# Routed expert tiles: the token rows turned by VectorE's block transpose in place of TensorE

**Profile.** How to read it: one execution, slowest core, us unless ns; L and a number is a source line. 1 busy time by engine, 2 the same in 40 slices (tenths; PEclk the granted TensorE clock), 3 DMA queues, 4 the chain that set the end, 5 groups by cost and what they waited for, 6 DMA issues and landing times.

```text
span 873.8 us, 21106 instructions
## 1 busy us (share of the span) xinstructions
PE 804.0 (92%) x6394; PEld 652.1 (75%) x6395; DVE 534.4 (61%) x1574; ACT 500.3 (57%) x1333; POOL 468.8 (54%) x617
## 2 busy tenths in 40 slices
PE   6989789889998999998999888998899999999995
PEld 3666579766877888876777655555899999999963
DVE  3788647838126888888777998584333333333326
ACT  2466465344427888888888764211555556555524
POOL 4988346500035556534555543777765555555545
PEclk9999999999999999999999999999999999999998
DMA  9610011100049999992411100756466565565546
GB/s 329 202 67 12 13 56 44 31 7 19 25 146 310 285 317 324 283 277 103 162 38 38 38 32 27 277 191 230 117 113 103 96 96 92 91 97 98 94 95 231
DMA packets 86787, 113.63 MB, mean 130 GB/s; under 512 B 8240, under 2 KB 77744, under 8 KB 86192
## 3 DMA queue, kind: packets, MB, share of 16 engines
q1 hardware_dynamic: 71536, 90.62, 34.5%
q0 software_dynamic: 14448, 19.34, 13.5%
q10 hardware_dynamic: 720, 2.63, 0.8%
HBM read 48.53 MB, written 64.05 MB: 129 GB/s over the span
## 4 chain that ended last, share of the span: by engine, by line
PE 60%; DVE 11%; POOL 10%; ACT 8%; issue 7%; DMA 2%; DVEq 0%; SPq 0%; ACTq 0%; POOLq 0%
PE bank L1045 42%; POOL grid L949 7%; PE bank L1530 5%; ACT arena L1887 3%; PE bank L1058 3%; PE bank L1503 3%; PE bank L1540 2%; DMA const<-in_const 1%; ACT arena L1898 1%; PE bank L1398 1%; DVE arena L2021 1%; DVE arena L2433 1%; PE bank L1167 1%; ACT arena L1670 1%; PE bank L1232 1%
## 5 line engine op out<-in xcount | busy, mean ns | idle before, releaser
L1045 PE MATMUL bank<-arena 128*128 128x256 f32 (+5 forms) x964 | 269.4, 415 | 13.2 <-ACT arena L1681 8.4
L1045 PEld LDWEIGHTS bank<-arena 128*128 128x128 f32 (+1 forms) x964 | 168.5, 191 | 72.0 <-issue 39.0
L1005 POOL DMA_INDIRECT ys<-arena x79 | 122.6, 1552 | 95.9 <-DVE arena L2552 73.2
L1045 PEld LDWEIGHTS bank<-arena,rows 128*128 128x128 f32 x1264 | 153.5, 192 | 9.0 <-ACT arena L1926 3.5
L1045 PE MATMUL bank<-arena,rows 128*128 128x128 f32 x1264 | 155.8, 276 | 2.8 <-ACT arena L1926 2.8
L1887 ACT ACTIVATE arena<-bank,arena 128x128 f32<-128x128 f32 x384 | 113.7, 420 | 5.7 <-DVE arena L2433 5.6
L1936 ACT COPY rows<-arena 128x1024 f32 x79 | 82.6, 1046 | 32.5 <-issue 32.5
L2541 DVE TENSOR_TENSOR arena<-arena,bank 128x256 f32<-128x256 f32 x79 | 33.3, 422 | 104.0 <-ACT arena L1921 103.9
L1898 ACT COPY arena<-bank 128x512 f32<-128x512 f32 x128 | 79.7, 623 | 21.1 <-PE bank L1530 20.2
L1530 PE MATMUL bank<-const,arena 128*128 128x128 f32 x512 | 80.5, 280 | 12.1 <-ACT arena L1898 9.4
L856 POOL TENSOR_TENSOR lr<-mv,const 128x1 f32<-128x1 f32 x48 | 9.1, 190 | 135.5 <-DVE mv L1973 135.4
(11 more groups left out here) (294 smaller groups left out, 1438.8 us busy)
## 6 DMA issues: line engine op xcount, KB each, us to landing
grid<-arena SPq DMA_DIRECT2D x1, 37264.0 KB, 135.6
arena<-in_f_w SPq DMA_DIRECT2D x18, 768.0 KB, 6.6
arena<-grid SPq DMA_DIRECT2D x79, 137.0 KB, 2.6
arena<-ys SPq DMA_DIRECT2D x8, 512.0 KB, 7.5
inT<-in_ctxT SPq DMA_DIRECT2D x30, 128.0 KB, 2.1
X<-in_x SPq DMA_DIRECT2D x1, 2048.0 KB, 15.8
arena<-in_c_w SPq DMA_DIRECT2D x2, 1024.0 KB, 7.2
ys<-arena SPq DMA_DIRECT2D x1, 2048.0 KB, 10.4
```

Source lines behind the costliest of these rows:

```text
L1005: pool.indirect_dma_start(ys, bass.IndirectOffsetOnAxis(ap=number, axis=0), s_y[t.ring(YR)], None, compute_op=ALU.add).then_inc(l_sy[t.rin ...
L1045: m = pe.matmul(o, lhs[k], rhs[k], start=k == 0, stop=k == n - 1)
```

**Timings so far.**

- time, median of 3 runs: 873.78 us (873.73 to 875.43)
- span of the profiled execution: 873.8 us
- TensorE matmuls busy: 804.0 us, 92%
- VectorE busy: 534.4 us, 61%
- ScalarE busy: 500.3 us, 57%
- GpSimd busy: 468.8 us, 54%
- DMA, mean over the span: 130 GB/s
- first load of a routed tile issued: 600.9 us
- last load of a routed tile issued: 825.5 us

**Computes.**

```python
topk_idx, tw = _route(x, router_w, bias)            # 4 of 16 experts, out of 2 of 4 groups
combine = (jax.nn.one_hot(topk_idx, E) * tw[..., None]).sum(1)
h = jnp.einsum('td,edf->etf', x, gate_w)            # gate_w, up_w: 16 x 256 x 256
u = jnp.einsum('td,edf->etf', x, up_w)
y = jnp.einsum('etf,efd->etd', silu(h) * u, down_w) # down_w: 16 x 256 x 256
routed = jnp.einsum('etd,te->td', y, combine)
sh = silu(x @ sh_gate_w) * (x @ sh_up_w) @ sh_down_w
out = layernorm(x + routed + sh)
```

**Modification.** Each tile's features are loaded as four pieces of 64 features, piece q to partitions 32q to 32q+31: partition i of a piece holds features 64q to 64q+63 of the tokens i, 32+i, 64+i and 96+i. A fifth load brings the expert weights and the row numbers. VectorE's transpose, which turns each 32x32 block in its place, writes `f_xT` from it. The features then lie in another order on the partitions, and the rows of the gate and up weights are put into the same order on the host. The transposes on TensorE and the copy on ScalarE are gone.

```diff
+LOADS = 16 * 5
...
-            grid_tiles = grid.rearrange("(a p) w -> p a w", p=P)
+            grid_rest = grid[:, D:XW].rearrange("(a p) w -> p a w", p=P)
+            grid_rows = grid[:, 0:D].rearrange("(a g i) (q w) -> q i a g w", g=NQ, i=RS, q=NQ)
 
             def load_slot(t):
...
-                sp.dma_start(s_x[t.ring(SR)], grid_tiles[:, bass.ds(tile, 1), :].rearrange("p a w -> p (a w)"))\
+                for q in range(NQ):
+                    sp.dma_start(s_x[t.ring(SR)][RS * q:RS * (q + 1), 0:D].rearrange("i (g w) -> i g w", g=NQ),
+                                 grid_rows[q, :, bass.ds(tile, 1), :, :].rearrange("i a g w -> i (a g) w"))\
+                        .then_inc(l_sx[t.ring(SR)], 16)
+                sp.dma_start(s_x[t.ring(SR)][:, D:XW], grid_rest[:, bass.ds(tile, 1), :].rearrange("p a w -> p (a w)"))\
                     .then_inc(l_sx[t.ring(SR)], 16)
...
-            def q_turn_(t):
-                pe.wait_ge(l_sx[t.ring(SR)], 16 * (t.lap(SR) + 1))
-                wait(pe, q_xc, t, 1, back=2)
-                transposes(bank[t.p][:, 0:D], lambda k: s_x[t.ring(SR)][:, k * P:(k + 1) * P], KC, P)\
-                    .then_inc(q_xp.sem, 1)
...
-            rolled(pe, [(q_up_, 1), (q_turn_, 0), (q_down_, 2)], UR, NSLOT)
+            rolled(pe, [(q_up_, 1), (q_down_, 2)], UR, NSLOT)
...
-            def q_turned_(t):
-                wait(act, q_xp, t, 1)
-                wait(act, q_up, t, 1, back=2)
-                act.copy(f_xT[:, t.p], bank[t.p][:, 0:D].rearrange("p (k t) -> p k t", k=KC))\
-                   .then_inc(q_xc.sem, 1)
...
-            rolled(act, [(q_silu_, 2), (q_turned_, 1), (q_weights_, 0)], UR, NSLOT)
+            rolled(act, [(q_silu_, 2), (q_weights_, 0)], UR, NSLOT)
...
+            def q_turned_(t):
+                dve.wait_ge(l_sx[t.ring(SR)], LOADS * (t.lap(SR) + 1))
+                wait(dve, q_up, t, 1, back=2)
+                dve.transpose(f_xT[:, t.p].rearrange("p k (g t) -> p g k t", g=NQ), s_x[t.ring(SR)][:, 0:D])\
+                   .then_inc(q_xc.sem, 1)
+
             def q_w_(t):
-                dve.wait_ge(l_sx[t.ring(SR)], 16 * (t.lap(SR) + 1))
...
-            rolled(dve, [(q_mul_, 1), (q_y_, 2), (q_w_, 0)], UR, NSLOT)
+            rolled(dve, [(q_turned_, 0), (q_mul_, 1), (q_y_, 2), (q_w_, 0)], UR, NSLOT)
...
+def quarter_rows():
+
+    k, q, j = np.meshgrid(np.arange(KC), np.arange(NQ), np.arange(RS), indexing="ij")
+    return ((q * KC + k) * RS + j).reshape(-1)
...
-            w = [n(v)[e] for v in (L1_ffn_gate_w, L1_ffn_up_w, L1_ffn_down_w)]
+            w = [n(L1_ffn_gate_w)[e][quarter_rows()], n(L1_ffn_up_w)[e][quarter_rows()], n(L1_ffn_down_w)[e]]
```

More of the change, by code:

```diff
@@ L664, in build @@
         h_yc = step("h_yc", 1)
-        q_xp = step("q_xp", 1, NSLOT)
         q_xc = step("q_xc", 1, NSLOT)
@@ L1014, in _ @@
             for b in range(DONE, B):
-                pool.wait_ge(l_sx[b // 2], 16 * ((NSLOT + SR - 1 - b // 2) // SR + 1))
+                pool.wait_ge(l_sx[b // 2], LOADS * ((NSLOT + SR - 1 - b // 2) // SR) + 16)
                 pool.tensor_tensor(t_y[:, b, 0, :], t_y[:, b, 0, :], t_y[:, b, 1, :], ALU.add).then_inc(t_pow, 1)
@@ L2552, in q_y_ @@
                 dve.tensor_scalar(s_y[t.ring(YR)], bank[6 + t.p][:, 0:D], s_w[t.p], None, ALU.mult).then_inc(q_yc.sem, 1)
-            rolled(dve, [(q_mul_, 1), (q_y_, 2), (q_w_, 0)], UR, NSLOT)
+            rolled(dve, [(q_turned_, 0), (q_mul_, 1), (q_y_, 2), (q_w_, 0)], UR, NSLOT)
             def t_sum_(b):
-                dve.wait_ge(l_sx[b // 2], 16 * ((NSLOT + SR - 1 - b // 2) // SR + 1))
+                dve.wait_ge(l_sx[b // 2], LOADS * ((NSLOT + SR - 1 - b // 2) // SR) + 16)
                 dve.tensor_tensor(t_y[:, b, 0, :], t_y[:, b, 0, :], t_y[:, b, 1, :], ALU.add).then_inc(t_add, 1)
```

**Outcome.** The kernel now needs 3.0% more time.

The changed kernel took 901.54 us (median of 4 runs, 899.74 to 901.78), the kernel before, on the same chip, 874.61 us (4 runs, 873.73 to 878.41): a ratio of 1.0298, with an interval of 1.0281 to 1.0316. It is slower by about 27 us. The profiled execution after has a span of 897.9 us.

What follows compares the result with a forecast made beforehand. TensorE alone, less 79 x 0.22 = 17.4 us, gave about 856.4 us; with scatters as next limit and slower landings, a 2.78 us tile left 79 x 0.09 = 7 us of gain: 867 us, between 856 and 890.

Steps and rivals of the forecast that it cites:

- What was said of TensorE: Routed stretch: TensorE sets the pace; removing its two transposes saves 0.22 of 2.87 us a tile, 17.4 us over 79 tiles.
- room for it: VectorE, busy about 15 of 40 us, can take one block transpose a tile; the same form took 447 ns elsewhere.
- The step that failed: Limits of a tile's time: TensorE, GpSimd's scatters and the DMA engines were counted, with 640 pieces for 128; SyncE's issuing was not.
- What was said of the small packets: DMA engines: 640 small pieces a tile at 25 to 35 ns; 0.2 us more of landing makes the tile 2.78 us.
- the strongest case for slower: Small pieces at 45 ns or more fill the DMA engines, landings pass 4.5 us: tile 3.07 us, kernel 890 us; slower 0.30.
- The chain of scatters: GpSimd: a scatter waits for the landing of the one two tiles back, allowing (1.55 + 3.8) / 2 = 2.68 us a tile.

**Why the prediction was wrong.**

**What was said of TensorE held, and was buried.** The prediction took the two transposes on TensorE as 0.22 us of each tile's 2.87 us, on the path, 17.4 us in all. With VectorE's transpose and the old single load together the kernel took 858.82 us against 875.43, a gain of 16.6 us. VectorE's block transpose took 446 ns, and there was room for it.

**The step that failed: the issuing engine was left out of the sum.** The prediction counted the pieces of a tile (640 for 128) and not the transfers that SyncE issues for them (5 for 1). It named TensorE, the scatters and the DMA engines as limits, and SyncE as none. The main cause of the 27 us is SyncE: five issues about 0.50 us apart, with the loop's other instructions, make a turn of 3.11 us for each tile, longer than the 2.87 us that a tile took before, and with no wait in it that could give way. The kernel before with nothing changed but its load cut into five issues took 900.78 us, where the whole change took 901.54. With the four piece loads put into one issue, which gathers 512 runs of 256 bytes too but other features, and the rest of the change kept, the kernel took 859.51 us. A sixth issue raised it to 962.08 us. The trace of the kernel before held a price already (ns min/median/max of the load's issues):

```profile
L799 SPq DMA_DIRECT2D arena<-grid x79: 332/333/449, 600.9 to 825.5; - x79
```

Five issues of 333 ns make 1.7 us. The register instructions and gaps beside them turned out to take 0.18 us for each.

**Why nothing of it showed before.** SyncE had 1 issue a tile and waited 99.9 of 160 us for ring buffers. That slack looks like freedom; four more issues used it up and more, and the waits of SyncE's queue fell to none. The ring of eight buffers can't help, since it evens out delays and not a rate.

**What was said of the small packets: wrong as a danger.** They were estimated at 25 to 35 ns each, 17 to 23 us of engine time a tile, and 45 ns or more made the strongest case for slower, by full DMA engines and scatters that land after more than 4.5 us, at 890 us. The 57 ns taken for a load packet of before were an average over 16 packets of 4 bytes a tile too; the 1,096-byte ones took 63 ns. In the changed kernel the 256-byte ones took 22 ns and the 72-byte ones 14 ns on average, and with the piece loads in one issue the loads of a tile took 0.288 x 16 x 40 us / 15 = 12.3 us of engine time. The scatters landed after a median of 3.8 us there, as before. Going from 128 pieces of 1,096 bytes to 640 small ones, in few issues either way, moved the time from 858.82 to 859.51 us, within the uncertainty. The kernel did come out slower, but not by this road.

The Trainium skill says, in "DMA: Bandwidth & Descriptors", section "Why small descriptors are slow", that each descriptor carries a fixed overhead, which weighs at 256 bytes. The traces agree that time shrinks less than bytes: packets of 1,096 bytes averaged 63 ns in the kernel before, those of 256 bytes 22 ns in the changed one. They show too that this cost no time here: with 512 such runs in one issue TensorE was busy throughout at a DMA share of 0.73.

**The chain of scatters was mis-sized.** The prediction took it for a floor of 2.68 us a tile, counting the 3.8 us of landing from the end of GpSimd's 1.55 us, and took 10 us of the gain away for it. This is GpSimd's timeline in the kernel with the piece loads in one issue (start, us, what, idle before it and until what; between the two lines stands one more scatter):

```profile
658.96 1.55 POOL L1009 DMA_INDIRECT ys<-arena  x1 [1.26 <-DMA ys<-arena]
...
663.72 1.55 POOL L1009 DMA_INDIRECT ys<-arena  x1 [1.27 <-DMA ys<-arena]
```

The scatter at 663.72 us waited for the landing of the one two before, at 658.96 us, and started 4.76 us after it, less than 1.55 + 3.8 = 5.35, and less even than with the shortest landing of that stretch, 1.55 + 3.5. Over 660 to 820 us that kernel made a tile every 2.63 us, under the claimed floor. One start that fitted, at 735.29 us in the kernel before, had been taken for a rule, though its own row names no landing as what ended the wait (`[1.78 <-issue]`).

**The sign of a full issuing queue.** The Trainium skill, in "Perfetto Trace Analysis", section "What 'DMA-bound' means", names as one way to be bound by DMA that the issuing engine's sequencer track is solid with DMA slices. The changed kernel's trace agrees in part: SyncE's track repeats every 3.11 us without a wait, but the five issues are 4 x 0.316 + 0.352 = 1.62 us of it, and the rest is register instructions and gaps. The same section says that large descriptors are what matters then. Here the measurement decides otherwise: with 256-byte pieces in fewer issues 859.51 us, with 1,024-byte rows in five issues 900.78 us. The Trainium skill's page "DMA: Bandwidth & Descriptors", section "Issuing engines are not separate DMA queues", calls the time to initiate a DMA usually small relative to the DMA itself; for one load here that is so (0.33 us against 2.6 us to landing), but issues of one engine add up while landings overlap: with two loads a tile, the second was issued 0.58 us after the first (705.49 and 704.91 us), whose kind lands after a median of 2.7 us.

**What stays open.** SyncE's turn of 3.11 us is the usual one; its mean from 660.41 to 819.34 us, over 50 turns, was 3.18 us, and the mean tile took 3.19 us. About every seventh turn is 0.35 us longer, with the same in the kernel before cut into five issues; what that is wasn't tried. Nor was the rearranged load in one issue, or some of the five issues given to another engine's queue, so no run shows the change's gain of 16.6 us with the features in the places where it needs them.

**What to carry to other kernels.**

Count the DMA issues that a loop turn puts on one engine's queue, price each at what the trace shows for its issue plus the register instructions and gaps around it (here 0.32 and 0.18 us), add the turn's other instructions, and set the sum beside the turn's time before asking what the bytes cost. An engine whose waits are long has slack only for as much as those waits; here 99.9 us in 55 waits were 1.8 us a tile, and four more issues of 0.50 us wanted 2.0. One transfer with many small pieces can be free where a few transfers with large ones are not: 859.51 us against 900.78.

**What the runs showed of the hardware.**

- Each of the routed loads has 16 packets of 4 bytes beside its pieces. From 700 to 740 us of the changed kernel these took 9 ns on average, load packets of 72 bytes 14 ns and of 256 bytes 22 ns; in the kernel before, those of 1,096 bytes took 63 ns. With the piece loads in one issue, 10,080 packets in 40 us beside 2,162 of the scatters left the scatters' median landing at 3.8 us, the same as before.
- The price of an issue on SyncE isn't fixed by its size: 32 partitions x 4 runs of 256 bytes took 316 ns, 128 partitions of 72 bytes 352 ns, and 64 partitions of 72 bytes 482 ns. One issue of 128 partitions x 4 runs of 256 bytes, as many pieces as four of the first kind, took 384 ns.
